# Attention over key tiles in twos: scores of the next two key tiles issued ahead of the second products, denominators and projections of the present two

## The chip, the cores and the metric

One Trainium2 chip, 8 cores. Every core runs the same program on one of the 8 sequences of the batch; nothing passes between the cores. The metric is the device time of the slowest core in microseconds (us), lower is better.

## The reference

One transformer layer on x of 8 sequences x 4096 tokens x 1024, float32:

```python
q, k, v = x @ Wq + bq, x @ Wk + bk, x @ Wv + bv        # 16 heads of 64
pattern = einsum('bhid,bhjd->bhij', k, q) / 8           # keys i, queries j
prob = softmax(pattern, axis=-2)                        # over the keys
out = einsum('bhis,bhid->bhsd', prob, v)
x = layernorm(x + concat(out) @ Wo + bo)
h = gelu(x @ w1 + b1)                                   # 4096 wide, exact gelu
y = layernorm(x + h @ w2 + b2)
```

## The kernel before

`build` writes five instruction streams by hand (`Tracer`: "pe", "act", "dve", "sp", "gp"), one for each engine. Every stream runs strictly in the order in which the Python code appends to it; `tr.wait(stream, sem, value)` puts a wait into one stream, and everything behind it on that stream waits too. DVE and ACT operations each also wait for the one before them on their own engine.

Phase A (lines 142 to 447): x is transposed on TensorE, q, k and v are projected and written to DRAM scratch, and the weights are cast to bf16 and written to scratch. It ends about 767 us into the span.

Phase B: an outer loop over 8 query chunks of 512 queries (`qc`, line 774), in each a loop over 8 pairs of heads (`p`, line 781), in each a loop over 32 key tiles of 128 keys (`kc`, line 845). For one key tile four small functions append the work:

- `scores(kc)`, line 796: two TensorE matmuls of 64 contraction rows, one for each head, in the upper and the lower half of the array's rows; they write the 128 x 1024 PSUM tile `ps_s[kc % 2]`. There are two such tiles.
- `do_exp(kc)`, line 809: one ACT instruction, exp of `ps_s[kc % 2]` into the SBUF tile `es_sb[kc % 2]` (128 x 1024, bf16). It waits for the scores, and for the denominators that last read its es_sb buffer.
- `pv(kc)`, line 819: the second products, two matmuls of 64 columns each in the left and right half of the array, added up in `ps_o` over the 32 key tiles. It waits for exp(kc); for kc = 0 also until DVE has copied `ps_o` out for the head pair before (`norm_done`).
- `denom(kc)`, line 831: the same with a tile of ones, added up in `ps_d`: the denominators.

The loop of one head pair in short: scores(0), exp(0), scores(1); then for each kc: pv(kc), denom(kc), scores(kc+2), exp(kc+1), and behind every odd kc one piece of the work of the query chunk before (`pump(1)`), two more behind kc = 3. After the loop DVE copies `ps_d` and `ps_o` (lines 860, 861), takes the reciprocal and multiplies, and one more piece follows.

The pieces come from the generator `make_post(qc - 1)` (line 608); its `yield`s cut it into 107 pieces, and 19 are taken by each head pair. In order: 8 output projections (8 full matmuls of 128 x 128 x 512 each, line 632); the layer norm (14 pieces: sums over partitions on TensorE at lines 551 and 554, Ln and Exp on ACT, a broadcast on TensorE, 8 pieces of DVE work) and 2 empty ones; 32 pieces of the first feed-forward matmul (8 matmuls each, line 665), with one Gelu of 7 us on ACT behind the 16th and one behind the 32nd (line 683); 32 of the second (8 matmuls each, line 709); the second layer norm (14) and an empty one; 4 pieces of transposes (line 738), each of which waits until the DMA of the one before it has written its output rows to `y`. So in query chunks 1 to 7 the head pairs p = 0 to 4 carry most of the matmul pieces, p = 5 the rest of the layer norm and the transposes, and p = 6 and 7 carry none. Query chunk 0 has no pieces at all, and those of query chunk 7 run alone at the end.

DMAs: SP loads the weights of the pieces, POOL loads k, v, q and the residual. K and V of head pair p + 1 are issued on POOL at the start of p, behind a wait for the last denominators that read their buffer.

Of the kernel before, what the change touches and what calls it, by code (L numbers as in the profile page):

```python
# [7 lines left out]
F32 = mybir.dt.float32  # L8
BF16 = mybir.dt.bfloat16
# [5 lines left out]
E = 1024  # L15
# [4 lines left out]
NKC = 32  # L20
NEC = 8
NMC = 8
NHFC = 32
NST = 8
# [51 lines left out]
def build(debug=(), phases="AB", nqc=NQC, nst=NST, sparts="LTAV"):  # L76
# [15 lines left out]
    bv_d = nc.dram_tensor("bv", [1, E], F32, kind="ExternalInput").ap()  # L92
# [20 lines left out]
    with ExitStack() as st0:  # L113
        tr = Tracer(nc, st0)
        SB = lambda *a: st0.enter_context(nc.sbuf_tensor(*a))
        PS = lambda *a: st0.enter_context(nc.psum_tensor(*a))
        pe, act, dve = "PE", "ACT", "DVE"

        ones_b1 = SB("ones_b1", [1, 128], BF16)
        ones_f1 = SB("ones_f1", [1, 128], F32)  # L120
        ones32 = SB("ones32", [128, 32], BF16)
        ones_c1f = SB("ones_c1f", [128, 1], F32)
# [5 lines left out]
        b1_pp = SB("b1_pp", [128, NHFC], F32)  # L128
        kap_pp = SB("kap_pp", [128, NEC], F32)
        xmean = SB("xmean", [128, NEC], F32)  # L130
        xpart2 = SB("xpart2", [128, NEC * NST], F32)
        xmean_b = SB("xmean_b", [128, NEC], BF16)
        bv_row = SB("bv_row", [1, E], BF16)

        tr.op("dve", lambda e: e.memset(ones_b1[:], 1.0))
        tr.op("dve", lambda e: e.memset(ones_f1[:], 1.0))
        tr.op("dve", lambda e: e.memset(ones32[:], 1.0))
        v_ones = tr.op("dve", lambda e: e.memset(ones_c1f[:], 1.0), sem=dve)
        v_id = tr.op("sp", lambda e: e.dma_start(id_f[:], idm_d), sem="s_id", n=16)
        v_bv = tr.op("gp", lambda e: e.dma_start(bv_row[:], bv_d), sem="g_bv", n=16)  # L140

        with ExitStack() as stA:
            SBA = lambda *a: stA.enter_context(nc.sbuf_tensor(*a))
            PSA = lambda *a: stA.enter_context(nc.psum_tensor(*a))

            xt_bf = [SBA(f"xt_bf{i}", [128, S], BF16) for i in range(NEC)]
            wq_sb = SBA("wq_sb", [128, NEC * E], BF16)
# [8 lines left out]

            pst = [PSA(f"pst{i}", [128, 512], F32) for i in range(2)]
            psq = [PSA(f"psq{i}", [128, 512], F32) for i in range(2)]
            psv = [PSA(f"psv{i}", [128, E], F32) for i in range(2)]

# [3 lines left out]
            for bd, pp_t, nch in ((bq_d, bq_pp, NEC), (bk_d, bk_pp, NEC),  # L164
# [6 lines left out]
                for j4 in range(0, nch, 4):  # L171
                    nb = min(4, nch - j4)
                    v_tp = None
                    for jj in range(nb):
# [10 lines left out]
                        sem=dve)  # L185
# [4 lines left out]
            for w_src, w_dst in wcast_list:  # L190
# [3 lines left out]
                    sem="g_wc", n=16)  # L194
# [216 lines left out]
            for stp in range(NST if alvl >= 5 else 0):  # L411
# [3 lines left out]
                for fc in range(NEC):  # L415
# [22 lines left out]
                    sem=f"s_qk{stp % 2}", n=16)  # L438
# [14 lines left out]
        wo_sb = [SB(f"wo_sb{i}", [128, E], BF16) for i in range(2)]  # L453
        w1_sb = [SB(f"w1_sb{i}", [128, E], BF16) for i in range(3)]
        w2_sb = [SB(f"w2_sb{i}", [128, HF // 2], BF16) for i in range(3)]
        es_sb = [SB(f"es_sb{i}", [128, 1024], BF16) for i in range(2)]
        o_sb = [SB(f"o_sb{i}", [128, S], BF16) for i in range(2)]
        hpre_sb = SB("hpre_sb", [128, 16 * 512], BF16)
        ones64 = SB("ones64", [128, 64], BF16)
# [46 lines left out]
        es_free = {}  # L506
# [247 lines left out]
        def pump(n=1):  # L754
            nonlocal post_gen
            for _ in range(n):
                if post_gen is None:
                    return
                try:
                    next(post_gen)  # L760
                except StopIteration:
                    post_gen = None
                    return
# [10 lines left out]
        for qc in qc_range:  # L774
            post_gen = make_post(qc - 1) if qc > 0 else None
            if qc == 0:
                tr.wait("pe", dve, v_ones64)
                load_q(0)
                load_kv(0)
                load_kv(1)  # L780
            for p in range(NP):
                b = p % 2
                if 1 <= p < NP - 1:
                    load_kv(p + 1)
                elif p == NP - 1 and qc + 1 in qc_range:
                    load_kv(0)
                sc_done = {}
                exp_done = {}

                def scores(kc, p=p, b=b):  # L790
                    if kc == 0:
                        tr.wait("pe", f"s_k{b}", v_k[b])
                        tr.wait("pe", "s_qb", v_q)
                    v = None
                    for hh in range(2):
                        fn = lambda e, p=p, b=b, kc=kc, hh=hh: e.matmul(  # L796
                            ps_s[kc % 2][:, hh * 512:(hh + 1) * 512],
                            k_sb[b][hh * 64:(hh + 1) * 64, kc * 128:(kc + 1) * 128],
                            q_sb[hh * 64:(hh + 1) * 64, p * 512:(p + 1) * 512],
                            start=True, stop=True, tile_position=(hh * 64, 0))  # L800
                        v = tr.op("pe", fn, sem=(pe if hh == 1 else None))
                    sc_done[kc] = v

                def do_exp(kc):
                    esb = kc % 2
                    tr.wait("act", pe, es_free.get(esb, 0))
                    tr.wait("act", pe, sc_done[kc])
                    exp_done[kc] = tr.op(
                        "act", lambda e, kc=kc, esb=esb: e.activation(  # L809
                            es_sb[esb][:], ps_s[kc % 2][:], AF.Exp, scale=SCALE))  # L810

                def pv(kc, p=p, b=b):
                    tr.wait("pe", act, exp_done[kc])
                    if kc == 0:
                        tr.wait("pe", f"s_v{b}", v_v[b])
                        tr.wait("pe", dve, norm_done)
                    esb = kc % 2
                    for hh in range(2):
                        tr.op("pe", lambda e, b=b, kc=kc, esb=esb, hh=hh: e.matmul(  # L819
                            ps_o[hh * 64:(hh + 1) * 64, :],  # L820
                            v_sb[b][:, kc * 128 + hh * 64: kc * 128 + (hh + 1) * 64],
                            es_sb[esb][:, hh * 512:(hh + 1) * 512],
                            start=(kc == 0), stop=(kc == NKC - 1),
                            skip_group_check=True,
                            tile_position=(0, hh * 64)))

                def denom(kc):
                    esb = kc % 2
                    v = None
                    for hh in range(2):  # L830
                        fn = lambda e, kc=kc, esb=esb, hh=hh: e.matmul(  # L831
                            ps_d[hh * 64:(hh + 1) * 64, :],
                            ones64[:],
                            es_sb[esb][:, hh * 512:(hh + 1) * 512],
                            start=(kc == 0), stop=(kc == NKC - 1),
                            skip_group_check=True,
                            tile_position=(0, hh * 64))
                        v = tr.op("pe", fn, sem=(pe if hh == 1 else None))
                    return v

                scores(0)
                do_exp(0)
                scores(1)
                vmm = 0
                for kc in range(NKC):
                    pv(kc)
                    vmm = denom(kc)
                    es_free[kc % 2] = vmm
                    if kc + 2 < NKC:
                        scores(kc + 2)  # L850
                    if kc + 1 < NKC:
                        do_exp(kc + 1)
                    if kc % 2 == 1:
                        pump(1)
                    if kc == 3:
                        pump(2)
                free_k[b] = vmm
                free_v[b] = vmm
                tr.wait("dve", pe, vmm)
                tr.op("dve", lambda e: e.tensor_copy(dD_sb[:], ps_d[:]))  # L860
                norm_done = tr.op("dve", lambda e: e.tensor_copy(oO_sb[:], ps_o[:]))  # L861
                tr.op("dve", lambda e: e.reciprocal(r_sb[:], dD_sb[:]))  # L862
                pcol = p * 512
                tr.op("dve", lambda e, pcol=pcol, qc=qc: e.tensor_tensor(
                    o_sb[qc % 2][0:64, pcol:pcol + 512],
                    oO_sb[0:64, :], r_sb[0:64, :], ALU.mult))
                o_last = tr.op("dve", lambda e, pcol=pcol, qc=qc: e.tensor_tensor(
                    o_sb[qc % 2][64:128, pcol:pcol + 512],
                    oO_sb[64:128, :], r_sb[64:128, :], ALU.mult))
                if p == NP - 1:  # L870
                    free_q = vmm
                pump(1)
            o_ready[qc] = o_last
            if qc + 1 in qc_range:
                load_kv(1)
                load_q(qc + 1)
            while post_gen is not None:
                pump(4)
# [56 lines left out]
```

How the kernel before makes its waits and increments, by code:

```python
    def wait(self, stream, sem, value):  # L49
        if value <= 0 or sem not in self.semh:
            return
        h = self.semh[sem]
        self.streams[stream].append(lambda e, h=h, v=value: e.wait_ge(h, v))
# [3 lines left out]
    def op(self, stream, fn, sem=None, n=1):  # L57
        ch = self.AUTO_CHAIN.get(stream)
        if ch is not None:
            self.wait(stream, ch, self.semv[ch])
            if sem is None:
                sem, n = ch, 1
            assert sem == ch
        if sem is None:
            self.streams[stream].append(fn)
            return None
        if sem not in self.semh:
            self._mk(sem)
        self.semv[sem] += n
        h = self.semh[sem]
        self.streams[stream].append(
            lambda e, fn=fn, h=h, n=n: fn(e).then_inc(h, n))
        return self.semv[sem]
```

## Time and profile before

| what | value |
| --- | --- |
| runs | 4673.96 us median of 3 (4670.48 to 4757.03) |
| profiled execution: span of its slowest core (core 3) | 4677.1 us |
| span of the other cores | 4651.0 to 4674.0 us |
| PE busy | 3609.9 us (77% of the span), 19264 matmuls |
| ACT busy | 2269.7 us (49%) |
| DVE busy | 1538.1 us (33%) |
| exps, line 809 | 2048 of 1024 ns each |
| mean granted TensorE clock, core 3 | 0.906 |

PE is TensorE's matmuls, PEld its weight loads, which overlap them; DVE is VectorE, ACT ScalarE, POOL GpSimd, SP SyncE. A matmul's busy time reaches from its start to its modelled end, so matmuls in a row overlap: the distance between starts tells what one costs in a stream. The granted clock is 1.00 where TensorE runs at 2.4 GHz and 0.50 where it runs at 1.2 GHz. In the views of time, "x2" is a number of instructions merged into one row, and the bracket at the end of a row gives the idle time of the engine ahead of it and what ended it.

### The profile page before, as it was taken

The page shows a single profiled execution, that of the slowest core. Times are in us where ns is not written, and L with a number is a line of the kernel's source. Part 1 is how long each engine was busy: PE and PEld are TensorE (multiplying, and loading weights), DVE is VectorE, ACT ScalarE, POOL GpSimd, SP SyncE. Part 2 cuts the span into 40 slices and gives each one's busy share as a digit, 9 for nine tenths or more (in the row PEclk, how much of TensorE's full clock was granted, in tenths as well). Part 3 has the DMA queues.
Part 4 walks back from the last instruction along what each step waited for, and adds up shares of the span by engine and source line. Part 5 has one row for each costly group of instructions (what it writes and reads, how often), then busy time and mean ns, then how long its engine had stood idle before and what let it go on. Part 6 is the DMA issues. An engine that isn't in the chain of part 4 may idle for free.

```text
span 4677.1 us, 57655 instructions; the slowest of 8 cores (4651.0 to 4677.1 us)
## 1 busy us (share of the span) xinstructions
PE 3609.9 (77%) x19264; PEld 1206.8 (26%) x19264; DVE 1538.1 (33%) x2006; ACT 2269.7 (49%) x2127; POOL 193.6 (4%) x344
## 2 busy tenths in 40 slices
PE   5355697777987788778887888788878887888766
PEld 2122232221322222222222222222222222222222
DVE  2233442114223422343233323332424232424243
ACT  0000003885557655755566556665566556555610
POOL 0001100000000000000000000000000000000000
PEclk9677798998999899989998999999999999999977
DMA  8765513112431234123412342223232322332243
GB/s 161 179 160 136 151 59 104 55 55 84 97 95 72 89 82 111 59 84 95 111 64 84 89 108 73 84 82 91 85 96 77 90 85 89 90 84 82 57 88 77
DMA packets 746247, 433.76 MB, mean 93 GB/s; under 512 B 679269, under 2 KB 695781, under 8 KB 728553
## 3 DMA queue, kind: packets, MB, share of 16 engines
q1 hardware_dynamic: 706714, 237.12, 20.6%
q0 software_dynamic: 39248, 192.96, 13.9%
q8 instruction: 164, 2.69, 0.3%
q14 instruction: 121, 0.99, 0.1%
HBM read 377.59 MB, written 77.59 MB: 97 GB/s over the span
## 4 chain that ended last, share of the span: by engine, by line
PE 58%; ACT 14%; DVE 12%; DMA 9%; issue 6%; POOL 1%; DVEq 0%; ACTq 0%; SPq 0%; POOLq 0%
ACT es_sb L809 11%; PE ps_o L819 11%; PE ps_s L796 9%; PE ps_d L831 6%; PE ps_w L665 5%; PE ps_g L709 5%; PE ps_w L709 5%; PE ps_g L665 5%; PE psq L316 3%; PE psq L420 2%; ACT h_sb L683 2%; PE psv L343 2%; DMA wcast<-w 2%; DVE r_sb L862 2%; DVE sq_sb L592 2%
## 5 line engine op out<-in xcount | busy, mean ns | idle before, releaser
L809 ACT ACTIVATE es_sb<-ps_s 128x1024 bf16<-128x1024 f32 x2048 | 2097.4, 1024 | 1310.8 <-PE ps_s L796 1155.0
L819 PE MATMUL ps_o<-es_sb,v_sb 128*64 128x512 bf16 x4096 | 856.2, 408 | 380.5 <-ACT es_sb L809 322.0
L796 PE MATMUL ps_s<-q_sb,k_sb 64*128 64x512 bf16 x4096 | 816.5, 401 | 105.2 <-DMA q_sb<-q_scr 84.7
L831 PE MATMUL ps_d<-es_sb,ones 128*64 128x512 bf16 x4096 | 836.6, 391 | 0.0
L819 PEld LDWEIGHTS ps_o<-es_sb,v_sb 128*64 128x64 bf16 x4096 | 257.7, 107 | 1030.5 <-issue 1027.7
L796 PEld LDWEIGHTS ps_s<-q_sb,k_sb 64*128 64x128 bf16 x4096 | 192.9, 93 | 967.1 <-issue 967.1
L809 ACT ACT_TABLE_LOAD x15 | 19.2, 1283 | 799.0 <-PE ps_s L796 798.4
L860 DVE COPY dD_sb<-ps_d 128x512 f32<-128x512 f32 x64 | 44.3, 692 | 853.1 <-PE ps_d L831 850.9
L709 PE MATMUL ps_w<-h_sb,w_sb 128*128 128x512 bf16 x1024 | 261.1, 406 | 77.2 <-ACT h_sb L683 77.2
L665 PE MATMUL ps_w<-h1b_sb,w_sb 128*128 128x512 bf16 x1024 | 265.5, 406 | 59.5 <-DVE h1b_sb L599 51.7
L831 PEld LDWEIGHTS ps_d<-es_sb,ones 128*64 128x64 bf16 x4096 | 258.2, 111 | 2.9
L665 PE MATMUL ps_g<-h1b_sb,w_sb 128*128 128x512 bf16 x1024 | 244.9, 382 | 3.2 <-DMA w_sb<-w_scr 3.2
L709 PE MATMUL ps_g<-h_sb,w_sb 128*128 128x512 bf16 x1024 | 238.6, 380 | 0.0
L676 DVE TENSOR_SCALAR hpre_sb<-ps_w,b_pp 128x512 bf16<-128x512 f32 x128 | 96.1, 751 | 391.6 <-PE ps_w L665 313.2
L270 PE MATMUL pst<-id_f,xnat 128*128 128x128 f32 x256 | 60.8, 390 | 210.4 <-DVE xt_bf L281 172.7
L862 DVE RECIPROCAL r_sb<-dD_sb 128x512 f32<-128x512 f32 x64 | 214.6, 3353 | 6.9 <-DVE oO_sb L861 0.5
L676 DVE TENSOR_SCALAR hpre_sb<-ps_g,b_pp 128x512 bf16<-128x512 f32 x128 | 96.1, 751 | 290.1 <-PE ps_g L665 285.3
L517 POOL DMA_DIRECT2D k_sb<-k_scr x64 | 33.9, 529 | 3244.5 <-PE ps_d L831 1718.1
L316 PE MATMUL psq<-xt_bf,wq_sb 128*128 128x512 bf16 x512 | 129.9, 421 | 32.2 <-DVE xpart L289 32.2
L709 PEld LDWEIGHTS ps_w<-h_sb,w_sb 128*128 128x128 bf16 x1024 | 96.9, 102 | 215.6 <-issue 128.7
L665 PEld LDWEIGHTS ps_w<-h1b_sb,w_sb 128*128 128x128 bf16 x1024 | 95.7, 102 | 198.7 <-issue 115.6
L721 DVE SCALAR_TENSOR_TENSOR y_sb<-ps_w,b_pp,h1f_sb 128x512 f32<-128x512 f32 x32 | 24.0, 751 | 325.1 <-PE ps_w L709 324.4
(93 smaller groups left out, 2411.7 us busy)
## 6 DMA issues: line engine op xcount, KB each, us to landing
k_sb<-k_scr POOLq DMA_DIRECT2D x64, 1024.0 KB, 5.2
v_sb<-v_scr POOLq DMA_DIRECT2D x64, 1024.0 KB, 7.3
w_sb<-w_scr SPq DMA_DIRECT2D x256, 256.0 KB, 3.2
w_sb<-w_scr SPq DMA_DIRECT2D x128, 512.0 KB, 4.6
xnat<-x SPq DMA_DIRECT2D x8, 2048.0 KB, 10.6
xt_f<-xtf_b SPq DMA_DIRECT2D x64, 256.0 KB, 2.2
w_scr<-wcast SPq DMA_DIRECT2D x64, 256.0 KB, 3.7
wo_sb<-wo_scr SPq DMA_DIRECT2D x64, 256.0 KB, 3.8
```

Of the source, the lines that this page charges most:

```text
L316: fn = lambda e, fc=fc, cc=cc, stp=stp, qb=qb: e.matmul(psq[qb][:], wq_sb[:, cc * E + fc * 128: cc * E + (fc + 1) * 128], xt_bf[cc][:, stp ...
L343: tr.op("pe", lambda e, j=j, cc=cc, stp=stp, vb=vb, half=half: e.matmul(psv[vb][:, half * 512:(half + 1) * 512], xt_bf[cc][:, stp * 512 + ...
L420: fn = lambda e, fc=fc, cc=cc, stp=stp, qb=qb: e.matmul(psq[qb][:], wk_sb[:, cc * E + fc * 128: cc * E + (fc + 1) * 128], xt_bf[cc][:, stp ...
L592: tr.op("dve", lambda e, c=c: e.tensor_tensor(sq_sb[:], src_sb[:, c * 512:(c + 1) * 512], rb_sb[:], ALU.mult))
L665: fn = lambda e, cc=cc, wb=wb, pb=pb: e.matmul(pwb[pb][:], w1_sb[wb][:, cc * 128:(cc + 1) * 128], h1b_sb[:, cc * 512:(cc + 1) * 512], star ...
L676: last_pw[pb] = tr.op("dve", lambda e, hc=hc, pb=pb: e.tensor_scalar(hpre_sb[:, (hc % 16) * 512:(hc % 16 + 1) * 512], pwb[pb][:], b1_pp[:, ...
L709: fn = lambda e, hc=hc, wb=wb, pb=pb: e.matmul(pwb[pb][:], w2_sb[wb][:, (hc % 16) * 128:(hc % 16 + 1) * 128], h2_sb[:, hc * 512:(hc + 1) * ...
L796: fn = lambda e, p=p, b=b, kc=kc, hh=hh: e.matmul(ps_s[kc % 2][:, hh * 512:(hh + 1) * 512], k_sb[b][hh * 64:(hh + 1) * 64, kc * 128:(kc + ...
L809: "act", lambda e, kc=kc, esb=esb: e.activation(es_sb[esb][:], ps_s[kc % 2][:], AF.Exp, scale=SCALE))
L819: tr.op("pe", lambda e, b=b, kc=kc, esb=esb, hh=hh: e.matmul(ps_o[hh * 64:(hh + 1) * 64, :], v_sb[b][:, kc * 128 + hh * 64: kc * 128 + (hh ...
L831: fn = lambda e, kc=kc, esb=esb, hh=hh: e.matmul(ps_d[hh * 64:(hh + 1) * 64, :], ones64[:], es_sb[esb][:, hh * 512:(hh + 1) * 512], start= ...
L862: tr.op("dve", lambda e: e.reciprocal(r_sb[:], dD_sb[:]))
```

## The change

The loop over key tiles goes by twos. Scores(0), scores(1), exp(0) and exp(1) stand ahead of the loop. Each step takes kc and kc + 1: TensorE waits until exp(kc + 1) is done, then issues the scores of kc + 2 and kc + 3 (both PSUM tiles are free at that point), and ACT gets their two exps; behind them TensorE gets pv of kc and kc + 1, then the denominators of both, then the piece. `es_sb` has four buffers instead of two. To make room, three small tiles of phase A (`ones_b1`, `xpart2`, `bv_row`) move into the scope of phase A; their memset and DMA are issued a few lines later. The pieces, their number and the steps after which they come stay as they were.

```diff
-        es_sb = [SB(f"es_sb{i}", [128, 1024], BF16) for i in range(2)]
+        es_sb = [SB(f"es_sb{i}", [128, 1024], BF16) for i in range(4)]
...
-                    esb = kc % 2
+                    esb = kc % 4
...
                 scores(0)
+                scores(1)
                 do_exp(0)
-                scores(1)
+                do_exp(1)
                 vmm = 0
-                for kc in range(NKC):
+                for kc in range(0, NKC, 2):
+                    if kc + 2 < NKC:
+                        tr.wait("pe", act, exp_done[kc + 1])
+                        scores(kc + 2)
+                        scores(kc + 3)
+                        do_exp(kc + 2)
+                        do_exp(kc + 3)
                     pv(kc)
-                    vmm = denom(kc)
-                    es_free[kc % 2] = vmm
-                    if kc + 2 < NKC:
-                        scores(kc + 2)
-                    if kc + 1 < NKC:
-                        do_exp(kc + 1)
-                    if kc % 2 == 1:
-                        pump(1)
-                    if kc == 3:
+                    pv(kc + 1)
+                    denom(kc)
+                    vmm = denom(kc + 1)
+                    es_free[kc % 4] = vmm
+                    es_free[(kc + 1) % 4] = vmm
+                    pump(1)
+                    if kc == 2:
                         pump(2)
```

## Rows read from the trace of the kernel before

**Rows 1.** The profile page: the span, and the costliest group of instructions.

```profile
span 4677.1 us, 57655 instructions; the slowest of 8 cores (4651.0 to 4677.1 us)
...
L809 ACT ACTIVATE es_sb<-ps_s 128x1024 bf16<-128x1024 f32 x2048 | 2097.4, 1024 | 1310.8 <-PE ps_s L796 1155.0
```

**Rows 2.** Busy time by stretch: query chunk 0; of chunk 2 p = 5 and 6.

```profile
core 3: us, PE busy (x) PEld busy (x) DVE busy (x) ACT busy (x) POOL busy (x), PEclk, DMA share, GB/s
768.00:1073.50 305.50, 243.45 (x1532) 67.44 (x1532) 42.76 (x35) 262.11 (x256) 7.35 (x14) 0.98 0.14 54
...
2381.90:2431.80 49.90, 36.80 (x222) 12.15 (x224) 22.71 (x29) 32.47 (x32) 0.81 (x2) 0.90 0.28 95
2431.80:2469.80 38.00, 30.16 (x196) 8.43 (x192) 6.15 (x6) 32.77 (x32) 1.05 (x2) 1.00 0.14 56
```

**Rows 3.** In order of time: two key tiles of query chunk 0 (start, length).

```profile
899.49 4.45 ACT L809 ACTIVATE es_sb<-ps_s 128x1024 bf16<-128x1024 f32 x4
...
900.66 0.41 PE L819 MATMUL ps_o<-es_sb,v_sb 128*64 128x512 bf16 x2 [0.17 <-ACT es_sb L809]
...
900.87 0.41 PE L831 MATMUL ps_d<-es_sb,ones 128*64 128x512 bf16 x2
...
901.21 0.39 PE L796 MATMUL ps_s<-q_sb,k_sb 64*128 64x512 bf16 x2
...
902.93 0.41 PE L819 MATMUL ps_o<-es_sb,v_sb 128*64 128x512 bf16 x2 [0.17 <-ACT es_sb L809]
```

**Rows 4.** In order of time: the seam between two head pairs of query chunk 0.

```profile
918.80 1.02 ACT L809 ACTIVATE es_sb<-ps_s 128x1024 bf16<-128x1024 f32 x1
...
919.97 0.41 PE L819 MATMUL ps_o<-es_sb,v_sb 128*64 128x512 bf16 x2 [0.53 <-ACT es_sb L809]
...
920.53 0.61 PE L796 MATMUL ps_s<-q_sb,k_sb 64*128 64x512 bf16 x4
...
921.08 2.14 ACT L809 ACTIVATE es_sb<-ps_s 128x1024 bf16<-128x1024 f32 x2 [1.25 <-PE ps_s L796]
...
923.36 0.41 PE L819 MATMUL ps_o<-es_sb,v_sb 128*64 128x512 bf16 x2
```

**Rows 5.** In order of time: two key tiles and a matmul piece, chunk 2.

```profile
2276.41 0.41 PE L819 MATMUL ps_o<-es_sb,v_sb 128*64 128x512 bf16 x2
...
2276.65 0.38 PE L831 MATMUL ps_d<-es_sb,ones 128*64 128x512 bf16 x2
...
2276.97 0.39 PE L796 MATMUL ps_s<-q_sb,k_sb 64*128 64x512 bf16 x2
...
2277.29 0.41 PE L819 MATMUL ps_o<-es_sb,v_sb 128*64 128x512 bf16 x2
...
2278.16 1.90 PE L709 MATMUL ps_g<-h_sb,w_sb 128*128 128x512 bf16 x8
...
2279.99 0.41 PE L819 MATMUL ps_o<-es_sb,v_sb 128*64 128x512 bf16 x2
```

**Rows 6.** In order of time: the end of the first Gelu, chunk 2.

```profile
2187.48 0.75 DVE L676 TENSOR_SCALAR hpre_sb<-ps_w,b_pp 128x512 bf16<-128x512 f32 x1 [8.63 <-ACT h_sb L683]
...
2188.67 2.14 ACT L809 ACTIVATE es_sb<-ps_s 128x1024 bf16<-128x1024 f32 x2
...
2189.84 0.64 PE L819 MATMUL ps_o<-es_sb,v_sb 128*64 128x512 bf16 x2 [7.67 <-ACT es_sb L809]
...
2190.84 0.61 PE L796 MATMUL ps_s<-q_sb,k_sb 64*128 64x512 bf16 x2
...
2191.60 1.02 ACT L809 ACTIVATE es_sb<-ps_s 128x1024 bf16<-128x1024 f32 x1 [0.79 <-PE ps_s L796]
...
2194.35 0.11 PEld L819 LDWEIGHTS ps_o<-es_sb,v_sb 128*64 128x64 bf16 x2 [0.42 <-issue]
```

**Rows 7.** Waits of PE (total, times, longest), chunk 2, p = 1.

```profile
PE ps_w L665 <- DVE h1b_sb L599: 4.8, 1, 4.8
```

**Rows 8.** The same of p = 5.

```profile
PE ps_w L738 <- DMA y<-out_sb: 5.9, 3, 2.3
```

More of the change, by code:

```diff
@@ L117, in build @@
         pe, act, dve = "PE", "ACT", "DVE"
-        ones_b1 = SB("ones_b1", [1, 128], BF16)
         ones_f1 = SB("ones_f1", [1, 128], F32)
@@ L130, in build @@
         xmean = SB("xmean", [128, NEC], F32)
-        xpart2 = SB("xpart2", [128, NEC * NST], F32)
         xmean_b = SB("xmean_b", [128, NEC], BF16)
-        bv_row = SB("bv_row", [1, E], BF16)
-        tr.op("dve", lambda e: e.memset(ones_b1[:], 1.0))
         tr.op("dve", lambda e: e.memset(ones_f1[:], 1.0))
@@ L139, in build @@
         v_id = tr.op("sp", lambda e: e.dma_start(id_f[:], idm_d), sem="s_id", n=16)
-        v_bv = tr.op("gp", lambda e: e.dma_start(bv_row[:], bv_d), sem="g_bv", n=16)
         with ExitStack() as stA:
@@ L144, in build @@
             PSA = lambda *a: stA.enter_context(nc.psum_tensor(*a))
+            ones_b1 = SBA("ones_b1", [1, 128], BF16)
+            xpart2 = SBA("xpart2", [128, NEC * NST], F32)
+            bv_row = SBA("bv_row", [1, E], BF16)
+            v_ones = tr.op("dve", lambda e: e.memset(ones_b1[:], 1.0), sem=dve)
+            v_bv = tr.op("gp", lambda e: e.dma_start(bv_row[:], bv_d), sem="g_bv", n=16)
             xt_bf = [SBA(f"xt_bf{i}", [128, S], BF16) for i in range(NEC)]
@@ L816, in pv @@
                         tr.wait("pe", dve, norm_done)
-                    esb = kc % 2
+                    esb = kc % 4
                     for hh in range(2):
@@ L827, in denom @@
                 def denom(kc):
-                    esb = kc % 2
+                    esb = kc % 4
                     v = None
```

## The prediction

> **What bounds the kernel now.** I read the page first: ACT's exps are its costliest group, 2048 of 1.024 us, and ACT idles 1310.8 us ahead of them, nearly all for the scores [rows 1]. So neither engine bounds the whole; the stages differ. The view by stretch shows two kinds. In a head pair without projection pieces (all 8 of query chunk 0 in 305.5 us, and p = 6 in 38.0) ACT is busy 32.8 of 38.0 us and TensorE 30.2 [rows 2]. The view in order of time tells who waits there: exps follow each other at (4.45 - 1.02) / 3 = 1.14 us, each pv starts 0.17 after an exp, and two key tiles take 902.93 - 900.66 = 2.27 us [rows 3]. ACT sets the pace, because the scores of kc + 1 are always done while exp(kc) runs. I call this a plain pair of key tiles. With a piece of 8 matmuls TensorE never idles: pv, denominators, scores, pv, denominators, scores and the piece take 2279.99 - 2276.41 = 3.58 us [rows 5], against 2.27 that ACT would need. That is a full pair.
>
> Counted from the order of the pieces (19 to a head pair, one a step, two more at the second step): query chunk 0 has 128 plain pairs. In each of chunks 1 to 7, p = 6 and 7 have 32; p = 5 has 16 without matmul pieces, 4 of them with transposes; p = 0, 1 and 4 have 10, 3 and 6 without; the other 61 are full.
>
> **The change, part by part.**
>
> *Plain pairs.* TensorE now waits for exp(kc + 1) before it issues the scores of kc + 2, and both PSUM tiles are in use until their exps end. So while the scores run, ACT has nothing. The hand-off can be read at the seam of two head pairs, where today it is exposed: the exp ends at 918.80 + 1.02 = 919.82 and TensorE starts at 919.97, 0.15 later; scores start at 920.53 and the exp at 921.08, 0.55 later; two exps then take 2.14 [rows 4]. New pair: 0.55 + 2.14 + 0.15 = 2.84 us, 0.57 more. Behind the waiting instruction on TensorE stand all products and denominators of the present pair, which is why the wait is not free although they could run; they then need 0.22 + 0.32 + 3 x 0.24 + 0.32 = 1.58 us with the scores (spacings from [rows 4, 5]), less than 2.84, so they hide under the exps.
>
> A plain head pair: 16 x 2.14 + 15 x 0.70 + the seam. The seam has one denominator more behind the last exp, 1.26 + 0.24 = 1.50. Sum 46.2 us against 38.0 [rows 2]: +8.2. There are 8 + 7 x 2 = 22: **+180 us**.
>
> *p = 5.* The 12 pairs without transposes: 12 x 0.57 x 7 = **+48**. The transposes wait for the output's DMA [rows 8] and keep their pace: 0.
>
> *Pairs without matmul pieces in p = 0, 1, 4.* Five of them hold matmuls or ACT work of the layer norm, which cover the hand-off; the three of p = 1 end in a wait of 4.8 us for DVE [rows 7], which shrinks by what they grow: 0, at most 3 x 0.57 x 7 = 12. The other 11: 11 x 0.57 x 7 = **+44**; 0 if the DVE work of the pieces paces them.
>
> *Full pairs.* The exps end 2.69 us after the first scores start, TensorE needs longer, so the wait is met. What changes is the order. Today a pair has five changes of the way the array is split (rows, columns, whole), after it three. Start to start, denominators to scores and scores to pv take 0.32 each, pv to denominators 0.24 [rows 5]; a second scores pair follows the first in 0.61 - 0.39 = 0.22 [rows 4]. New pair: 0.22 + 0.32 + 3 x 0.24 + 0.32 + the piece 1.83 = 3.41, so 0.17 less. In 427 pairs: **-73**. Bounds: 0, and 0.26, as where TensorE had just waited (0.21 without a change, 0.34 with one [rows 3]): -111. What the rows show is a change that costs some 0.08 to 0.13 us, less than the 0.38 to 0.41 from a matmul's start to its end. The Trainium skill, TensorEngine Tiling, Key Properties, says that changing the tiling mode drains TensorE; the trace agrees that a change costs something, but the next matmul starts before the modelled end of the last.
>
> *Seams into p = 0 to 4.* Today pv(0), its denominators and scores(2) run while exp(1) runs, so at 923.36, 2.83 us after scores(0), one key tile's work of some 0.9 us is done [rows 4]. After, TensorE stands until exp(1) is done, 2.84 us, with nothing of it done. 5 x 0.9 x 7 = **+31**; at least 0.
>
> *First Gelu.* Today TensorE stops 7.67 us behind it, for the exp that is queued there, and the next piece comes only behind the products of that exp [rows 6]. After, the exps of both key tiles stand ahead of the Gelu, so TensorE goes through one more pair and the next piece as soon as DVE frees its PSUM tile (2187.48 + 0.75 = 2188.23); at the lower clock the piece takes about 3.1, so the state that today is reached at 2194.35 comes at about 2191.4. -2.9 x 7 = **-20**. The second Gelu falls on the end of p = 2 and its piece waits for it in both kernels: 0.
>
> *Clock.* A plain pair's TensorE is busy 1.6 of 2.84 us, today 30.2 of 38.0 at a granted clock of 1.00 (2.4 GHz); p = 5, where TensorE has more idle time, has 0.90 [rows 2], a fifth of it at 1.2 GHz. At that level scores to exp is 2191.60 - 2190.84 = 0.76 [rows 6], 0.21 more. All 513 lengthened pairs: 108 us. Ends 0 and +108; I take p = 5's fifth: **+22**.
>
> *The rest, 0.* Four es_sb buffers take away a wait that no row shows (ACT waits for scores). The moved memsets and one DMA lie at the start of phase A, beside the loading of x. The pieces issue the same DMAs in the same order on SP and POOL, at most one key tile's products later than now; K and V loads wait for the same last denominators.
>
> Sum: 180 + 48 + 44 - 73 + 31 - 20 + 22 = +232. The span read is 4677.1, 3 us above the median of the runs: 4674 + 232, about **4905 us**, +5%.
>
> **The rivals.**
>
> A, *the clock*: TensorE stops 1.3 us in every plain pair, and its clock falls and rises all the time, so that the lengthened pairs run at the lower level: 4674 + 210 + 108 = 4992. For it: p = 5 and the stretch behind the Gelu, where the clock fell after idle time of 7.67 us [rows 2, 6]. Against it: at the lower level TensorE would be busy for most of the pair (twice the streaming time of 1.58 us, of 3.05), and where it is busy throughout, as in the full pairs, 8 matmuls take 1.83 us, which is 2.4 GHz [rows 5]. The Trainium skill, TensorE: Matmul & The Clock Gate, section on psum-queue depth-cycling, has it that short idle spells between groups of matmuls are enough to make the clock swing; no stretch of this trace repeats such spells of 1.3 us, so it stays open.
>
> B, *the hand-off hides* (not slower): TensorE comes to the wait only when the exps are done, as in the full pairs. Then the plain terms fall away: -73 + 31 - 20 = -62, 4612 us, and with 0.26 per full pair 4574. It decides from the point at which a plain pair grows by less than 0.30 us (513 x 0.30 - 62 = 92, 2% of the time). Against it: TensorE's 1.58 us would have to last longer than 2.84, and the 0.55 and 0.15 are on the path by the code, since both PSUM tiles are held by the exps.
>
> C, *each change of the split costs a whole matmul*, 0.41 - 0.24 = 0.17: two fewer save 0.34, 427 x 0.34 = 145 instead of 73: 4833. Against it are the 0.32 of [rows 5]. This is what the drain of the Trainium skill's TensorEngine Tiling page would give if nothing of it overlapped.
>
> **How the numbers follow.** Forecast 75%, A 11%, C 6%, B 8%. The range: down to C with half of the 44 us missing, 4811, so 4800; up to A, 4992, and the forecast with nothing saved in full pairs, 4978, so 5000. Outside are B and the tails of A and C. A measurement of this kernel can tell about 2% from no change, 4580 to 4767. Forecast, A and C are slower: 92%. B is no change, 6%, or with the higher saving faster, 2%.
>
> **What would show it.** In the changed kernel's query chunk 0: exps in twos, 0.70 us of idle ACT waiting for scores behind every second one, head pairs of 46 us, chunk 0 some 66 us longer; p = 6 and 7 the same. Full pairs of 3.4 us with TensorE never idle. The wait of 7.7 us behind the first Gelu shorter, its place taken by a shorter one ahead of the next scores. The granted clock of p = 6 tells A. If chunk 0 kept its 305 us, the hand-off term is wrong and with it the forecast; if full pairs kept 3.58, the order of the split costs nothing.

## The result and the profile after

The changed kernel is slower: 4851.41 us median against 4670.48 before, ratio 1.0374 with the 95% interval 1.0353 to 1.0396, so about +175 us. The forecast was 4905 us (+5%), in a range of 4800 to 5000. The medians here and below include runs in which the cores of one die were slower throughout; the ratios, and the runs called counted below, leave those out.

The page of the slowest core (core 0 here); the exps' row ends with ACT's idle time ahead of them and what ended it:

```profile
span 4849.9 us, 58398 instructions; the slowest of 8 cores (4801.5 to 4849.9 us)
...
L810 ACT ACTIVATE es_sb<-ps_s 128x1024 bf16<-128x1024 f32 x2048 | 2095.3, 1023 | 1495.6 <-PE ps_s L797 1398.9
L797 PE MATMUL ps_s<-q_sb,k_sb 64*128 64x512 bf16 x4096 | 670.3, 405 | 786.9 <-ACT es_sb L810 677.1
L820 PE MATMUL ps_o<-es_sb,v_sb 128*64 128x512 bf16 x4096 | 688.7, 415 | 29.8 <-ACT es_sb L810 25.5
```

On the page of before the second products have the waits for exps:

```profile
L819 PE MATMUL ps_o<-es_sb,v_sb 128*64 128x512 bf16 x4096 | 856.2, 408 | 380.5 <-ACT es_sb L809 322.0
```

ACT's idle time rose by 185 us over [rows 1], and a wait has appeared that the page of before did not show: TensorE stands 677 us ahead of the scores until an exp is done. Ahead of the second products it stood 322 us for exps before and 25.5 now, so its waits for exps grew by about 380 us in all.

Busy time by stretch, query chunk 0 and p = 6 of chunk 2 (columns as in [rows 2], the third last is the granted clock):

```profile
764.95:1134.71 369.76, 216.23 (x1532) 67.45 (x1532) 42.77 (x35) 261.89 (x256) 7.34 (x14) 0.96 0.12 45
2019.50:2065.80 46.30, 27.03 (x196) 8.42 (x192) 6.13 (x6) 32.74 (x32) 1.05 (x2) 0.96 0.12 46
```

Chunk 0 went from 305.5 to 369.8 us, p = 6 from 38.0 to 46.3, with the same busy time on ACT. In order of time, a plain pair of key tiles there:

```profile
2029.68 1.02 ACT L810 ACTIVATE es_sb<-ps_s 128x1024 bf16<-128x1024 f32 x1
...
2030.85 0.61 PE L797 MATMUL ps_s<-q_sb,k_sb 64*128 64x512 bf16 x4 [1.24 <-ACT es_sb L810]
...
2031.38 0.62 PE L820 MATMUL ps_o<-es_sb,v_sb 128*64 128x512 bf16 x4
2031.39 2.14 ACT L810 ACTIVATE es_sb<-ps_s 128x1024 bf16<-128x1024 f32 x2 [0.69 <-PE ps_s L797]
...
2031.84 0.60 PE L832 MATMUL ps_d<-es_sb,ones 128*64 128x512 bf16 x4
...
2033.67 0.61 PE L797 MATMUL ps_s<-q_sb,k_sb 64*128 64x512 bf16 x4 [1.24 <-ACT es_sb L810]
```

This is the hand-off: the exp ends at 2030.70, the scores start 0.15 later, the next exp 0.54 after that, and the pair takes 2033.67 - 2030.85 = 2.82 us where it took 2.27 [rows 3]. TensorE idles 1.24 us in each, although pv(kc) and denom(kc), which stand behind the wait and need only exp(kc), could have run in part of it. The full pair, with a piece of 8 matmuls:

```profile
1789.99 0.60 PE L797 MATMUL ps_s<-q_sb,k_sb 64*128 64x512 bf16 x4
...
1790.53 0.62 PE L820 MATMUL ps_o<-es_sb,v_sb 128*64 128x512 bf16 x4
...
1790.98 0.60 PE L832 MATMUL ps_d<-es_sb,ones 128*64 128x512 bf16 x4
...
1791.51 1.90 PE L666 MATMUL ps_w<-h1b_sb,w_sb 128*128 128x512 bf16 x8
...
1793.35 0.61 PE L797 MATMUL ps_s<-q_sb,k_sb 64*128 64x512 bf16 x4
```

1793.35 - 1789.99 = 3.36 us with no wait, against 3.58 [rows 5].

The length of each head pair, from one copy of the denominators on DVE to the next (chunk 0 from its first exp on), mean over the 8 cores, and for p over query chunks 1 to 7 (us):

| kernel | chunk 0 | p 0 | p 1 | p 2 | p 3 | p 4 | p 5 | p 6 | p 7 |
| --- | --- | --- | --- | --- | --- | --- | --- | --- | --- |
| before | 305.7 | 74.2 | 62.7 | 73.4 | 75.7 | 64.8 | 49.8 | 38.0 | 38.0 |
| changed | 369.9 | 77.5 | 59.0 | 70.5 | 73.6 | 64.5 | 53.5 | 46.3 | 46.3 |
| two waits | 300.7 | 73.7 | 59.8 | 69.6 | 73.3 | 63.2 | 49.6 | 37.5 | 37.5 |
| alternating | 388.4 | 79.3 | 61.6 | 73.6 | 77.3 | 71.0 | 57.4 | 48.7 | 48.8 |
| twos where full | 303.0 | 76.9 | 58.9 | 70.6 | 73.7 | 64.7 | 50.3 | 38.2 | 37.8 |
| across head pairs | 289.9 | 75.2 | 60.7 | 69.1 | 68.5 | 61.7 | 50.4 | 36.0 | 35.5 |

### The profile page after: what moved, and what is told of

Read it like the earlier page. It is cut to its first block, busy times and chain, and to the rows that moved or that the text cites. A ratio compares the mean times of both kernels' runs of the same rounds, so it can differ in the third digit from the quotient of the medians.

```text
span 4849.9 us, 58398 instructions; the slowest of 8 cores (4801.5 to 4849.9 us)
## 1 busy us (share of the span) xinstructions
PE 3401.1 (70%) x19049; PEld 1225.0 (25%) x19264; DVE 1538.1 (32%) x2006; ACT 2267.5 (47%) x2127; POOL 193.5 (4%) x344
## 4 chain that ended last, share of the span: by engine, by line
PE 50%; ACT 25%; DVE 9%; DMA 8%; issue 6%; POOL 1%; ACTq 1%; SPq 0%; DVEq 0%; POOLq 0%
ACT es_sb L810 23%; PE ps_s L797 9%; PE ps_o L820 5%; PE ps_w L710 5%; PE ps_w L666 5%; PE ps_g L710 5%; PE ps_g L666 4%; PE ps_d L832 4%; PE psq L317 3%; ACT h_sb L684 2%; PE psq L421 2%; PE psv L344 2%; DMA wcast<-w 2%; DMA y<-out_sb 1%; DMA xt_f<-xtf_b 1%
## 5 line engine op out<-in xcount | busy, mean ns | idle before, releaser
L797 PE MATMUL ps_s<-q_sb,k_sb 64*128 64x512 bf16 x4096 | 670.3, 405 | 786.9 <-ACT es_sb L810 677.1
L820 PE MATMUL ps_o<-es_sb,v_sb 128*64 128x512 bf16 x4096 | 688.7, 415 | 29.8 <-ACT es_sb L810 25.5
L832 PE MATMUL ps_d<-es_sb,ones 128*64 128x512 bf16 x4096 | 656.8, 402 | 0.0
L797 PEld LDWEIGHTS ps_s<-q_sb,k_sb 64*128 64x128 bf16 x4096 | 134.2, 95 | 1282.6 <-issue 1282.6
L832 PEld LDWEIGHTS ps_d<-es_sb,ones 128*64 128x64 bf16 x4096 | 247.5, 116 | 233.9 <-issue 49.2
L820 PEld LDWEIGHTS ps_o<-es_sb,v_sb 128*64 128x64 bf16 x4096 | 153.5, 111 | 520.9 <-issue 520.9
L271 PE MATMUL pst<-id_f,xnat 128*128 128x128 f32 x256 | 58.9, 380 | 212.1 <-DVE xt_bf L282 181.8
L666 PEld LDWEIGHTS ps_g<-h1b_sb,w_sb 128*128 128x128 bf16 x1024 | 92.6, 98 | 143.6 <-issue 49.1
```

Of the source, the lines that this page charges most:

```text
L666: fn = lambda e, cc=cc, wb=wb, pb=pb: e.matmul(pwb[pb][:], w1_sb[wb][:, cc * 128:(cc + 1) * 128], h1b_sb[:, cc * 512:(cc + 1) * 512], star ...
L797: fn = lambda e, p=p, b=b, kc=kc, hh=hh: e.matmul(ps_s[kc % 2][:, hh * 512:(hh + 1) * 512], k_sb[b][hh * 64:(hh + 1) * 64, kc * 128:(kc + ...
L820: tr.op("pe", lambda e, b=b, kc=kc, esb=esb, hh=hh: e.matmul(ps_o[hh * 64:(hh + 1) * 64, :], v_sb[b][:, kc * 128 + hh * 64: kc * 128 + (hh ...
L832: fn = lambda e, kc=kc, esb=esb, hh=hh: e.matmul(ps_d[hh * 64:(hh + 1) * 64, :], ones64[:], es_sb[esb][:, hh * 512:(hh + 1) * 512], start= ...
```

## The experiments

The theory is that of the prediction: plain pairs pay an exposed hand-off, because one wait for exp(kc + 1) holds back both scores; full pairs gain from two fewer changes of the array's split. All edits are to the changed kernel unless said otherwise.

**Two waits.**

```diff
-                        tr.wait("pe", act, exp_done[kc + 1])
+                        tr.wait("pe", act, exp_done[kc])
                         scores(kc + 2)
+                        tr.wait("pe", act, exp_done[kc + 1])
                         scores(kc + 3)
```

> The changed kernel, with its one wait split: scores(kc+2) wait for exp(kc) alone, scores(kc+3) for exp(kc+1). Order of every engine otherwise as in the changed kernel. Hand-off theory (the loss is the idle ACT between exp(kc+1) and exp(kc+2), because the wait holds the scores back): ACT no longer idles in plain pairs, plain head pairs come back from 46.3 to about 38.0 us, full pairs keep the 3.36 us of the changed kernel; against 4670 before: 427 x -0.22 = -94, first Gelu -19, seams into the matmul head pairs 5 x 7 x 0.65 = +23, so about 4580 us. Rival (work in twos is what costs: products and denominators come late and in lumps, wherever the wait is): stays near 4851 us, plain head pairs near 46.

Measured: 4587.53 us median, ratio to before 0.9829 (0.9777 to 0.988): a gain of some 1.7%, clear of 0, though the interval does not settle whether it is 2%. Chunk 0 took 300.7 us, p = 6 37.5. In order of time, chunk 0:

```profile
899.12 6.60 ACT L810 ACTIVATE es_sb<-ps_s 128x1024 bf16<-128x1024 f32 x6
...
900.29 0.39 PE L797 MATMUL ps_s<-q_sb,k_sb 64*128 64x512 bf16 x2 [0.53 <-ACT es_sb L810]
...
901.60 0.39 PE L797 MATMUL ps_s<-q_sb,k_sb 64*128 64x512 bf16 x2
...
902.52 0.39 PE L797 MATMUL ps_s<-q_sb,k_sb 64*128 64x512 bf16 x2 [0.53 <-ACT es_sb L810]
```

Six exps run back to back, and each second pair of scores (901.60) comes without a wait. The order of every engine is that of the changed kernel; only what the first scores wait for differs. So the whole loss hangs on the wait, and the rival (work in twos costs as such) falls. The gain of the full pairs stays: in p = 3 of all cores the median pair takes 3.35 us. This version is faster than both kernels.

**The order alternating, the early wait kept.**

```diff
                         scores(kc + 2)
-                        scores(kc + 3)
                         do_exp(kc + 2)
-                        do_exp(kc + 3)
                     pv(kc)
-                    pv(kc + 1)
                     denom(kc)
+                    if kc + 2 < NKC:
+                        scores(kc + 3)
+                        do_exp(kc + 3)
+                    pv(kc + 1)
                     vmm = denom(kc + 1)
```

> The changed kernel with the same early wait for exp(kc+1), but in the order scores(kc+2), pv(kc), denominators(kc), scores(kc+3), pv(kc+1), denominators(kc+1), piece: five changes of the array's split per pair again. Split theory (the gain in full pairs is two fewer changes of the split): full pairs go back from 3.36 to about 3.58 us, plain pairs stay at 2.83, so 4851 + 427 x 0.22 = about 4945 us. Rival (the gain in full pairs comes from the scores being issued ahead, not from the split): full pairs keep 3.36, about 4851 us.

Measured: 5057.09 us, ratio 1.0823 (1.0798 to 1.0847). Full pairs did what the split theory says; the starts of two pieces in a row, chunk 2, p = 3:

```profile
1960.59 1.90 PE L710 MATMUL ps_g<-h_sb,w_sb 128*128 128x512 bf16 x8
...
1964.17 1.90 PE L710 MATMUL ps_w<-h_sb,w_sb 128*128 128x512 bf16 x8
```

3.58 us again, and p = 1 to 3 together grew by 9.4 us over the changed kernel, where 45 full pairs x 0.22 make 9.9. But the total is 112 us above what was expected. By the table the excess stands in chunk 0 (18.5 us over the changed kernel) and in p = 4 to 7 (15.3 a chunk, of which full pairs make 2.2). Chunk 0 shows how it comes about; busy time by stretch of its second and third head pair, and two plain pairs of each:

```profile
804.80:850.60 45.80, 28.97 (x195) 7.99 (x192) 6.11 (x5) 32.77 (x32) 1.05 (x2) 1.00 0.14 47
850.60:905.90 55.30, 48.43 (x196) 9.95 (x192) 6.13 (x6) 32.77 (x32) 1.05 (x2) 0.54 0.10 38
```

```profile
815.88 0.39 PE L797 MATMUL ps_s<-q_sb,k_sb 64*128 64x512 bf16 x2 [1.01 <-ACT es_sb L810]
...
818.71 0.39 PE L797 MATMUL ps_s<-q_sb,k_sb 64*128 64x512 bf16 x2 [1.01 <-ACT es_sb L810]
```

```profile
859.52 0.61 PE L797 MATMUL ps_s<-q_sb,k_sb 64*128 64x512 bf16 x2 [0.33 <-ACT es_sb L810]
...
862.99 0.61 PE L797 MATMUL ps_s<-q_sb,k_sb 64*128 64x512 bf16 x2 [0.33 <-ACT es_sb L810]
```

At 2.4 GHz the pair takes 2.83 us, at 1.2 GHz 3.47, and this head pair stays at the lower level for most of its length. Over all cores the plain head pairs reach from 45.8 us at a granted 1.00 to 56.2 at 0.52. The fall itself comes behind the seam ahead of it, inside the first pair:

```profile
853.20 0.39 PE L797 MATMUL ps_s<-q_sb,k_sb 64*128 64x512 bf16 x2 [2.23 <-ACT es_sb L810]
...
854.11 0.61 PE L797 MATMUL ps_s<-q_sb,k_sb 64*128 64x512 bf16 x2
...
856.04 0.61 PE L797 MATMUL ps_s<-q_sb,k_sb 64*128 64x512 bf16 x2 [0.33 <-ACT es_sb L810]
```

So the loss is the one that rival A of the prediction named, lengthened pairs at the lower level, but in another kernel and not by A's route: the idle spells inside the pairs did not make the clock fall (1.01 us in each pair at a granted 1.00); it fell behind the 2.23 us of the seam.

**The changed loop only where the matmul pieces are**, and **only where they are not.** Each has the loop of before in the other head pairs; the complement's condition is `qc == 0 or p >= 5`.

```diff
+                if qc > 0 and p < 5:
...
+                    for kc in range(0, NKC, 2):
...
+                else:
...
+                    for kc in range(NKC):
...
```

> The changed loop only in head pairs 0 to 4 of query chunks 1 to 7 (where the matmul pieces are), the loop of before everywhere else. If the two terms are separate: the head pairs 0 to 4 move as in the changed kernel, +3.3 -3.7 -2.9 -2.0 -0.2 = -5.5 us per chunk, 7 chunks: 4670 - 38 = about 4632 us, and head pairs 6 and 7 and chunk 0 keep 38.0 us each. Rival (one term feeds on the other, as where the clock carries over from the plain stretches): another sum than this by over 30 us.

> The complement: the changed loop in query chunk 0 and in head pairs 5 to 7 of the other chunks, the loop of before in head pairs 0 to 4. If the terms are separate: chunk 0 +64, head pairs 5, 6, 7 +3.7 +8.3 +8.3 in 7 chunks = +142, so 4670 + 206 = about 4876 us, slower than the whole change. Rival as for the complement: another sum by over 30 us.

Measured: ratios 0.993 (0.9903 to 0.9957) and 1.0444 (1.0421 to 1.0468), that is -33 and +207 of 4670; expected were -38 and +206. Their sum, +174, is the +175 of the whole change; each interval is some 12 us wide to either side, and the first gain, under 1%, is clear of 0. The terms are separate within that: some 207 us lost in chunk 0 and p = 5 to 7, some 33 won in the others.

**Pv and denominators alternating, scores still in a block.**

```diff
                     pv(kc)
-                    pv(kc + 1)
                     denom(kc)
+                    pv(kc + 1)
                     vmm = denom(kc + 1)
```

> The changed kernel with pv and denominators alternating, pv(kc), denominators(kc), pv(kc+1), denominators(kc+1), scores ahead in a block as in the changed kernel. Pv and denominators split the array alike, so the number of changes of the split stays at three. Split theory: same time as the changed kernel, 4851 +- 15 us, full pairs 3.36. Rival (the gain in full pairs comes from having equal kinds of products behind each other, whatever the split): full pairs go up by some 0.1 to 0.2 us, 4851 + 427 x 0.15 = about 4915 us.

Measured: 4841.02 and 4841.54 us in the two runs counted (the median of all four is 4904), inside the expected band; each head pair is within 0.7 us of the changed kernel's, and the median pair of p = 3 takes 3.36 us. What counts is how often the split changes, not which products of the same split stand side by side.

**The wait at every key tile**, in the loop of before.

```diff
                     pv(kc)
                     vmm = denom(kc)
                     es_free[kc % 4] = vmm
-                    if kc + 2 < NKC:
-                        scores(kc + 2)
                     if kc + 1 < NKC:
                         do_exp(kc + 1)
+                    if kc + 2 < NKC:
+                        tr.wait("pe", act, exp_done[kc + 1])
+                        scores(kc + 2)
```

> The loop of before, one key tile at a time (es_sb in four buffers), with the wait of the changed kernel put ahead of every scores(kc+2): exp(kc+1) must be done. This doubles the suspected cost, one exposed hand-off of 0.70 us per key tile instead of per two. Hand-off theory: plain head pairs 32 x 1.02 + 31 x 0.70 + 1.3 = 55.7 us (38.0 before, 46.3 changed); in full pairs the tile without a piece takes 1.72 and the one with it 0.32 + 1.83 + 0.24 + 0.32 = 2.71, so 4.43 a pair instead of 3.58; total 4670 + 22 x 17.7 + 7 x 23 x 1.17 + 427 x 0.85 = about 5600 us. Rival (the idle ACT costs little as such): well under 5300.

Measured: 5738.66 us in the one run counted (the median of both is 5783), well on the side of the hand-off. It is 140 above the expectation, and again the clock is low: core 7, the slowest, has a mean of 0.785, and in chunk 0 its key tiles take

```profile
901.24 0.61 PE L797 MATMUL ps_s<-q_sb,k_sb 64*128 64x512 bf16 x2 [0.32 <-ACT es_sb L810]
...
903.17 0.61 PE L797 MATMUL ps_s<-q_sb,k_sb 64*128 64x512 bf16 x2 [0.33 <-ACT es_sb L810]
```

1.93 us instead of 1.72, at 1.2 GHz (0.61 us for two scores, 0.39 at 2.4 GHz). 32 x 1.93 = 62 us is the head pair there; over all cores plain head pairs reach down to 54.7 us at a granted 1.00, where 55.7 were expected.

**Two waits, carried across head pairs.** Added to the two-waits variant:

```diff
...
                         do_exp(kc + 2)
                         do_exp(kc + 3)
+                    elif p + 1 < NP:
+                        ahead = ({}, {})
+                        tr.wait("pe", act, exp_done[kc])
+                        scores(0, p=p + 1, b=1 - b, sc_done=ahead[0])
+                        tr.wait("pe", act, exp_done[kc + 1])
+                        scores(1, p=p + 1, b=1 - b, sc_done=ahead[0])
+                        do_exp(0, sc_done=ahead[0], exp_done=ahead[1])
+                        do_exp(1, sc_done=ahead[0], exp_done=ahead[1])
...
```

> The variant with two waits, carried across the seam of two head pairs: the scores and exps of key tiles 0 and 1 of the next head pair are issued in the last step of the present one, ahead of its last second products and denominators (not from one query chunk to the next). Seam theory (seams cost exposed hand-offs, and into the head pairs with matmul pieces also a stretch at the lower clock behind the idle TensorE): plain seams -1.0 us, 21 of them = -21; seams into p = 1 to 5 of 7 chunks -1.5 to -2.5 each, 35 x -2 = -70; so 4587 - 91 = about 4500 us. Rival (seams are hidden or their work is only moved): stays at 4587.

Measured: 4548.31 us median, ratio 0.9699 (0.9683 to 0.9716), the fastest kernel here. Of the -91 forecast some -60 came, by the ratios (0.0130 of 4670) and by the table alike. The plain seams gave more than the -21 expected, -35 (chunk 0 289.9 against 300.7, -1.5 at each of 7; p = 6 and 7 together -3.5 a chunk). The head pairs p = 1 to 5 gave -36 of -70: p = 3 gained 4.8 and p = 4 1.5, but p = 1, 2 and 5 hardly moved, and p = 0 lost 1.5. Waits of TensorE in query chunk 2 (core 5; total, times, longest) name what stands there now:

```profile
PE ps_w L666 <- DVE h1b_sb L600: 6.0, 1, 6.0
...
PE ps_g L666 <- DMA w_sb<-w_scr: 3.1, 1, 3.1
```

In the two-waits variant the first is 2.9 us there, and the second is not among its nine longest: in this chunk TensorE comes sooner to work that DVE or a weight load has not finished.

## Why the prediction was right

**Plain pairs: right, in mechanism and size.** Forecast 46.2 us a plain head pair, measured 46.3; 180 us in sum, measured 64 + 7 x 16.7 = 181. Two waits removed it and the wait at every tile enlarged it.

**Full pairs: right, somewhat small.** Forecast 3.41 us, measured 3.36, so -94 instead of -73. The products and denominators in a row follow each other in 0.21 to 0.23 us rather than 0.24, and each of the two saved changes is worth 0.11. The Trainium skill, TensorEngine Tiling (Array Packing), Key Properties, says that changing the tiling mode drains TensorE. The runs agree that a change costs time; the whole drain of rival C, 0.34 for two, did not show: 0.22.

**p = 5: mis-sized.** Forecast +48, measured 7 x 3.7 = +26. The ordinary pairs grew by 0.52 to 0.56 us, close to the 0.57 forecast; the term is too high by two places that I did not look at. I left the transposes at their pace, but the first piece of them lay in TensorE's own time before and now lies under the exps:

```profile
1986.05 0.61 PE L797 MATMUL ps_s<-q_sb,k_sb 64*128 64x512 bf16 x4 [1.24 <-ACT es_sb L810]
...
1987.57 0.65 PE L739 MATMUL ps_w<-id_f,h1f_sb 128*128 128x128 f32 x4
...
1988.88 0.61 PE L797 MATMUL ps_s<-q_sb,k_sb 64*128 64x512 bf16 x4 [0.21 <-ACT es_sb L810]
```

The pair with 8 transposes takes 2.83 us, no more than one without. From exp to exp, mean over the cores and query chunks 1 to 7, the four pairs with transposes changed by -0.9 us together, which is 6 of the 22 us. Most of the rest is the opening of the head pair: its first two pairs, which TensorE ran largely at 1.2 GHz in the kernel before, took 3.58 and 3.05 us there and 2.85 and 2.95 in the changed kernel, -0.8 instead of the +1.1 forecast, 14 us in 7 chunks.

**Head pairs 0 to 4 besides the full pairs: right in sum, in part by luck.** Measured 7 x (-5.5) + 94 = +56; forecast 44 + 31 - 20 = +55. By head pair it fits less well: for p = 0 and 4 together the forecast comes to +8.1 us a chunk, for p = 1, 2 and 3 to +0.9, -2.0 and +0.9; the table, with 0.22 added back for each full pair, gives +6.6, -0.8, +0.6 and +1.5. The first Gelu was as forecast:

```profile
1782.48 0.75 DVE L677 TENSOR_SCALAR hpre_sb<-ps_w,b_pp 128x512 bf16<-128x512 f32 x1 [8.63 <-ACT h_sb L684]
...
1783.38 3.32 PE L666 MATMUL ps_w<-h1b_sb,w_sb 128*128 128x512 bf16 x8 [5.55 <-DVE hpre_sb L677]
...
1786.63 0.61 PE L797 MATMUL ps_s<-q_sb,k_sb 64*128 64x512 bf16 x4
```

From DVE's first add to the state forecast there are 4.15 us, 6.87 in [rows 6]: -2.7, forecast -2.9. The seams cost in another way than I wrote; into p = 2, with the stretch around it here and in the kernel before:

```profile
1761.61 0.61 PE L797 MATMUL ps_s<-q_sb,k_sb 64*128 64x512 bf16 x4
...
1764.44 0.61 PE L797 MATMUL ps_s<-q_sb,k_sb 64*128 64x512 bf16 x4 [2.23 <-ACT es_sb L810]
...
1766.03 3.47 PE L666 MATMUL ps_w<-h1b_sb,w_sb 128*128 128x512 bf16 x8
```

```profile
1761.10:1775.20 14.10, 11.72 (x58) 4.20 (x58) 8.31 (x8) 7.35 (x7) 0.00 (x0) 0.88 0.68 207
2168.10:2180.20 12.10, 10.78 (x59) 3.89 (x58) 8.36 (x8) 6.34 (x6) 0.00 (x0) 1.00 0.81 244
```

TensorE idles 2.23 us, and the piece behind it runs at 1.2 GHz, 3.47 us instead of the 1.90 of the other pieces; before, at a granted 1.00, it did not. Over all cores and query chunks 1 to 7 the clock fell in the 8 us behind 53 of the 56 seams into p = 2, and behind none in the kernel before. So part of my clock term lies here.

**Clock: right not to follow rival A, wrong where I put the term.** Plain stretches are at a granted 0.96, and their pairs keep 2.82 to 2.83 us: the +22 for them was not there. With the p = 5 and full-pair terms (22 and 21) this makes 65 us. The table's means over the cores add up to +166, 66 below the +232 forecast; the slowest core's time rose by 175.

**Rivals.** B (the hand-off hides) is refuted by the plain pairs. C is refuted by the full pairs, 0.22 us less and not 0.34; its time, 4833 us, lies nearer to the 4851 measured than the forecast does, but only because other terms of the sum were too high. A did not happen in this kernel: 1.24 us of idle TensorE in every plain pair left the clock at 0.96. One of the arguments against it was miscounted, since twice 1.58 us is 3.16, more than the 3.05 us of which it was to be most.

The alternating order and the wait at every tile show that plain pairs can run at the lower level for long stretches. The Trainium skill, TensorE: Matmul & The Clock Gate, section on psum-queue depth-cycling, has short idle spells between groups of matmuls make the clock swing; as rival A reads it, that would have given 4992 us. The traces of the changed and the alternating kernel do not bear it out for their plain pairs: there the clock falls behind the seams alone (last section).

## What to carry to other kernels

With two buffers between a producer and a consumer, each refill should wait for its own buffer alone; one wait for the later of the two turns double buffering into lockstep and exposes a full hand-off (0.70 us here) per two tiles. Matmuls that split the array alike belong side by side: two fewer changes gave 0.22 us of 3.58, and the gain can be had without the loss. Cost a reordering apart for the stages that TensorE bounds and for those that ACT bounds: here some 33 us were won in the one and 207 lost in the other.

## What the runs showed of the hardware

In the plain head pairs of the changed and the alternating kernel the clock fell behind the seams and nowhere else. A trace has 168 seams between head pairs of which the second is plain (21 on each of 8 cores); counted from the granted clock, it fell within 4.5 us of DVE's copy of the denominators at this many of them:

| kernel | seams with a fall | TensorE's longest idle spell at the seam, us | longest stretch at 1.2 GHz behind a fall, us |
| --- | --- | --- | --- |
| before | 13 | 1.3 to 1.5 | under 4 |
| changed | 129 | 2.2 | under 7 |
| two waits | 76 | 1.1 | under 7 |
| alternating | 147 | 2.1 to 2.2 | 55 |
| across head pairs | 0 | 0.6 | none |

In none of these five did it fall later in a plain head pair, with 1.24 us of idle TensorE in each pair of the changed kernel and 1.01 in the alternating one. With the wait at every key tile, where the clock was low already at 54 of the seams, five falls came later. The longest spell alone does not decide, since the seams with 1.1 us (two waits) had more falls than those with 1.3 to 1.5 us (before).

TensorE can stay at 1.2 GHz while it looks busy: in the alternating kernel a whole head pair ran at a granted 0.54 with 0.33 us of idle time in each 3.47 us, and the one before it, same instructions, at 1.00 with 1.01 idle in 2.83. The changed kernel, with the same matmuls in one burst, fell at nearly as many seams and was back at 2.4 GHz within 7 us. Why one order is held at the lower level and the other is not stays open.
